# Negated maxima of the last unit added by matmuls, and a new order of TensorE's work around the last two units

**Trace summary.** The page is one execution under the profiler, slowest core; times in us unless marked ns, Lnnn a source line. Parts: engine busy times, 40 slices in busy tenths (PEclk is TensorE's granted clock), DMA queues, the critical chain, the costliest instruction groups (busy, mean ns, idle before and its releaser), DMA issues.

```text
span 190.8 us, 4074 instructions
## 1 busy us (share of the span) xinstructions
PE 164.1 (86%) x1529; PEld 113.1 (59%) x1529; DVE 122.4 (64%) x324; ACT 79.3 (42%) x156; POOL 70.2 (37%) x108
## 2 busy tenths in 40 slices
PE   6489999659989999979889999967699999999860
PEld 2168887524567677756666666423476776876440
DVE  3553864288668789999952872799567645535462
ACT  2014535320177456574759531494424432233200
POOL 1230769461061937813947201057675300000000
PEclk9859999955599999999999999999999999999998
DMA  5996799999572289728219399723398639100006
GB/s 175 266 317 260 189 200 239 209 216 220 95 294 82 88 299 308 228 74 340 74 40 372 107 359 286 194 66 106 107 255 228 197 91 287 41 3 3 0 3 220
DMA packets 16957, 34.05 MB, mean 178 GB/s; under 512 B 2792, under 2 KB 11176, under 8 KB 16936
## 3 DMA queue, kind: packets, MB, share of 16 engines
q1 hardware_dynamic: 16168, 31.14, 56.4%
q0 software_dynamic: 768, 2.62, 4.9%
HBM read 23.92 MB, written 2.36 MB: 138 GB/s over the span
## 4 chain that ended last, share of the span: by engine, by line
PE 53%; DVE 18%; DMA 9%; ACT 6%; issue 5%; POOL 5%; SPq 2%; DVEq 0%; POOLq 0%; ACTq 0%
PE pair L1040 12%; PE pair L1031 5%; DVE nm L1190 4%; PE pair L1106 4%; PE pair L803 4%; PE pair L800 3%; PE pair L757 3%; PE pair L862 3%; PE pair L888 3%; DMA b_qk<-in_bqk 3%; DMA pack<-spl 3%; DVE res L1169 3%; PE pair L836 2%; PE pair L1024 2%; DMA pack<-nmt 2%
## 5 line engine op out<-in xcount | busy, mean ns | idle before, releaser
L1190 DVE TENSOR_REDUCE nm<-pair 128x2 f32<-128x512 f32 (+1 forms) x48 | 31.9, 686 | 7.4 <-PE pair L803 7.0
L485 POOL TENSOR_SCALAR_AFFINE_SELECT pt<-pt 128x512 f32<-128x512 f32 (+1 forms) x24 | 18.8, 787 | 29.5 <-ACT pt L606 29.4
L1040 PE MATMUL pair<-y,onehot 128*128 128x256 bf16 x204 | 26.3, 273 | 1.8 <-ACT y L731 1.1
L606 ACT ACTIVATE pt<-pair 128x1024 f32<-128x1024 f32 x24 | 24.0, 1022 | 8.4 <-PE pair L836 8.1
L1040 PEld LDWEIGHTS pair<-y,onehot 128*128 128x128 bf16 x204 | 18.9, 98 | 7.3 <-issue 4.9
L800 PE MATMUL pair<-causal,id 128*128 128x256 bf16 (+1 forms) x48 | 16.9, 352 | 5.2 <-DVE nm L1190 4.7
L803 PE MATMUL pair<-pack 96*128 96x256 bf16 (+1 forms) x128 | 21.2, 276 | 0.0
L1363 DVE SCALAR_TENSOR_TENSOR yr<-pair,gate,y 128x256 f32<-128x256 f32 x16 | 7.0, 480 | 19.7 <-ACT y L731 19.7
L557 POOL DMA_INDIRECT grow<-xrow,tok_i x16 | 15.8, 987 | 7.7 <-issue 2.4
L757 PE MATMUL pair<-xnt,w_qk 128*128 128x256 f32 x64 | 17.2, 428 | 0.9 <-ACT xnt L582 0.7
L731 ACT ACTIVATE y<-pair,gate 128x256 bf16<-128x256 f32 x16 | 6.7, 470 | 22.7 <-PE pair L1106 20.3
(11 more groups left out here) (145 smaller groups left out, 290.9 us busy)
## 6 DMA issues: line engine op xcount, KB each, us to landing
w<-in_w SPq DMA_DIRECT2D x16, 768.0 KB, 5.6
w<-in_w SPq DMA_DIRECT2D x16, 384.0 KB, 6.5
pack<-spl SPq DMA_DIRECT2D x16, 256.0 KB
pack<-spl SPq DMA_DIRECT2D x16, 128.0 KB
x_sb<-in_x SPq DMA_DIRECT2D x4, 256.0 KB, 5.6
x_tok<-x_sb SPq DMA_DIRECT2D x32, 32.0 KB
xrow<-rows SPq DMA_DIRECT2D x3, 320.0 KB, 2.8
out<-x_tok SPq DMA_DIRECT2D x3, 256.0 KB, 2.5
```

Source lines behind the costliest of these rows:

```text
L485: pool.affine_select(out=v, in_=v, compare_op=ALU.is_ge, fill=0.0, base=0, pattern=[[0, 4 if j < 2 else 8], [1, P]], channel_multiplier=-1)\
L606: act.activation(pt[:, n % (2 * STP), :], ps[1 + n % 2][:, :], ACT.Exp).then_inc(exp_done, 1)
L1040: mm = pe.matmul(bank(t // 2)[:, (t % 2) * C:(t % 2 + 1) * C], onehot[:, g % 4, t * P:(t + 1) * P], y3[:, g % 4, n, :], start=False, stop= ...
L1190: dve.tensor_reduce(nm[:, u % 2, qt, h0:h0 + nh], bank(p % 2).rearrange("q (h k) -> q h k", k=w), AX.X, ALU.max, negate=True).then_inc(max ...
```

**Starting point.**

| what | value |
|---|---|
| median of 3 runs | 192.61 us (192.07 to 194.05) |
| the profiled execution's own time | 192.61 us |
| its span | 190.8 us |
| TensorE busy | 164.1 us, 86% |
| VectorE busy | 122.4 us, 64% |
| ScalarE busy | 79.3 us, 42% |
| GpSimd busy | 70.2 us, 37% |
| chain that ended last: TensorE / VectorE / DMA / ScalarE | 53% / 18% / 9% / 6% |

**Computes.**

```python
x = x + attn(layernorm(x))      # 16 heads of 16 channels, causal softmax, projection by w_proj
x = x + moe(layernorm(x))       # 64 experts, top 8 per token, capacity 32 per expert

def attn(x):
    q, k, v = split(x @ w_attn + b_attn)
    att = einsum('bhqd,bhkd->bhqk', q, k) / sqrt(D)
    att = where(causal, att, -inf)
    y = softmax(att) @ v
    return y @ w_proj + b_proj

def moe(x):
    logits = x @ router_w.T     # softmax, top 8, weights normalised
    ...                         # tokens in order per expert, those beyond 32 dropped
    h = silu(xg @ w1.T) * (xg @ v1.T)
    return scatter_add(weights * (h @ w2))
```

**Modification.** The unit u = 7 no longer sends its negated maxima by DMA into the packed queries. GpSimd makes a constant `head_rows` of 16 rows, with a one in the two rows that belong to a head, and every matmul of `scores_t(7, j)`, now of 96 rows, is followed by a 16-row matmul of `head_rows` with `nmt` that accumulates into the same columns. Its first step waits for the ScalarE copy instead of the DMA. In TensorE's order `scores_t(6, 1)` and `scores_t(6, 2)` move from behind the loop to places inside its last turn, the second ahead of `pv(5)`, and unit 7's steps follow `pv(5)`. Then comes `pv(6)`, and the two halves of the third sequence's projection, `project(2, 0)` and `project(2, 1)`, come behind `pv(6)` and behind `pv(7)`; before, both stood ahead of `pv(6)`. ScalarE's order follows: two exponentials of unit 6 move ahead of `copy_yv(5)`, and `copy_yt(5)` goes behind the second exponential of unit 7.

```diff
--- before.py
+++ after.py
@@ -98,6 +98,7 @@
         id32 = sb("id32", [P, P], F32)
         id16 = sb("id16", [P, P], BF16)
         causal = sb("causal", [P, P], BF16)
+        head_rows = sb("head_rows", [2 * HG, HG], BF16)
         before = sb("before", [P, 7, P], BF16)
         ones = sb("ones", [P, 4 * P], BF16)
         zero16 = sb("zero16", [P, P], BF16)
@@ -255,6 +256,7 @@
         s_ps, max_done = sem("s_ps"), sem("max_done")
         nmp_ready = sem("nmp_ready")
         negrow_in = [sem(f"negrow_in{n}") for n in range(2)]
+        head_ready = sem("head_ready")
         st_ps, exp_done, causal_done = sem("st_ps"), sem("exp_done"), sem("causal_done")
         pv_ps, yv_ready, yv_ps, yn_ready, yt_ps, yt_ready = (sem("pv_ps"), sem("yv_ready"), sem("yv_ps"),
                                                              sem("yn_ready"), sem("yt_ps"), sem("yt_ready"))
@@ -378,8 +380,9 @@
                 if s <= NU:
                     u = s - 1
                     sp.wait_ge(misc_free, MISC["negmax", u] + 1)
-                    sp.dma_start(pack[u // 2][KP:KP + 2, :, 0, u % 2, :], nmt[:, u % 2, :])\
-                      .then_inc(negrow_in[u % 2], 16)
+                    if u < NU - 1:
+                        sp.dma_start(pack[u // 2][KP:KP + 2, :, 0, u % 2, :], nmt[:, u % 2, :])\
+                          .then_inc(negrow_in[u % 2], 16)
                 if s == 1:
                     for b in range(B):
                         sp.wait_ge(packed[b], 16 * N_PACK)
@@ -497,6 +500,11 @@
                     pool.affine_select(out=before[:, 3:7, :], in_=before[:, 3:7, :], compare_op=ALU.is_ge, fill=0.0,
                                        base=0, pattern=[[0, 4], [1, P]], channel_multiplier=-1).then_inc(moe_const, 1)
                 elif part == 1:
+                    link(pool.memset(head_rows[:, :], 0.0))
+                    link(pool.affine_select(out=head_rows[:, :], in_=head_rows[:, :], compare_op=ALU.not_equal,
+                                            fill=1.0, base=0, pattern=[[-1, HG]], channel_multiplier=1))
+                    pool.affine_select(out=head_rows[:, :], in_=head_rows[:, :], compare_op=ALU.not_equal, fill=1.0,
+                                       base=-HG, pattern=[[-1, HG]], channel_multiplier=1).then_inc(head_ready, 1)
                     link(pool.memset(spread[:, :, :], 0.0))
                 elif part == 2:
                     pool.affine_select(out=spread[:, :, :].rearrange("e g (q c) -> e g q c", q=EG),
@@ -663,17 +671,18 @@
                 if router is not None:
                     copy_logits(router)
                 if s == NU - 1:
+                    exp_piece(STP * (NU - 2) + 1)
                     copy_negmax(NU - 1)
-                if s >= 2:
+                    exp_piece(STP * (NU - 2) + 2)
+                elif s >= 2:
                     copy_yv(s - 2)
                 if router is not None and s < NU - 1:
                     router_exps(router)
 
-            exp_piece(STP * (NU - 2) + 1)
-            exp_piece(STP * (NU - 2) + 2)
-            copy_yt(NU - 3)
+            copy_yv(NU - 3)
             exp_piece(STP * (NU - 1))
             exp_piece(STP * (NU - 1) + 1)
+            copy_yt(NU - 3)
             exp_piece(STP * (NU - 1) + 2)
             router_exps(B - 3)
             copy_yv(NU - 2)
@@ -823,7 +832,11 @@
             def scores_t(u, j):
 
                 b, g, n = u // 2, u % 2, STP * u + j
-                if j == 0:
+                by_matmul = u == NU - 1
+                if j == 0 and by_matmul:
+                    pe.wait_ge(misc_free, MISC["negmax", u] + 1)
+                    pe.wait_ge(head_ready, 1)
+                elif j == 0:
                     pe.wait_ge(negrow_in[u % 2], 16 * (u // 2 + 1))
                 if n == 0:
                     pe.wait_ge(r_ready, 4 * B)
@@ -831,14 +844,15 @@
                 if n >= 2:
                     pe.wait_ge(exp_done, n - 1)
                 o = ps[1 + n % 2]
-                if j < 2:
-                    for h in range(4):
-                        mm = pe.matmul(o[:, h * T:(h + 1) * T], k_of(b, g, 4 * j + h, 0, P, KP + 2),
-                                       q_of(b, g, 4 * j + h, 0, T, KP + 2), start=True, stop=True)
-                else:
-                    for h in range(HG):
-                        mm = pe.matmul(o[:, h * P:(h + 1) * P], k_of(b, g, h, P, T, KP + 2),
-                                       q_of(b, g, h, P, T, KP + 2), start=True, stop=True)
+                rows = KP if by_matmul else KP + 2
+                for h in range(4) if j < 2 else range(HG):
+                    head, lo = (4 * j + h, 0) if j < 2 else (h, P)
+                    w = T - lo
+                    mm = pe.matmul(o[:, h * w:(h + 1) * w], k_of(b, g, head, lo, lo + P, rows),
+                                   q_of(b, g, head, lo, T, rows), start=True, stop=not by_matmul)
+                    if by_matmul:
+                        mm = pe.matmul(o[:, h * w:(h + 1) * w], head_rows[:, head:head + 1].to_broadcast([2 * HG, P]),
+                                       nmt[:, u % 2, lo:T], start=False, stop=True)
                 mm.then_inc(st_ps, 1)
 
             def pv(u):
@@ -958,6 +972,8 @@
                 if s > 1 and proj is None:
                     scores_t(s - 1, 0)
                 scores(s, 5)
+                if s == NU - 1:
+                    scores_t(NU - 2, 1)
                 if proj is not None:
                     project(proj, 1)
                     scores_t(s - 1, 0)
@@ -965,23 +981,22 @@
                     logits(router)
                 if s == NU - 1:
                     negmax(NU - 1)
+                    scores_t(NU - 2, 2)
                 for p in range(EARLY.get(s, 0)):
                     scores(s + 1, p)
                 if s >= 2:
                     pv(s - 2)
 
-            scores_t(NU - 2, 1)
+            scores_t(NU - 1, 0)
             queries_on_partitions(NU - 3)
-            scores_t(NU - 2, 2)
+            scores_t(NU - 1, 1)
             dims_on_partitions(NU - 3)
-            scores_t(NU - 1, 0)
-            scores_t(NU - 1, 1)
+            scores_t(NU - 1, 2)
+            pv(NU - 2)
             project(B - 2, 0)
-            scores_t(NU - 1, 2)
-            project(B - 2, 1)
-            pv(NU - 2)
             pe.wait_ge(max_done, PIECES * NU)
             pv(NU - 1)
+            project(B - 2, 1)
             queries_on_partitions(NU - 2)
             transpose_xn2(B - 2)
             queries_on_partitions(NU - 1)
```

**Outcome.** Change in run time: +6.2%.

The change makes the kernel 6.25% slower: the ratio of the time after to the time before is 1.0625, 95% interval 1.0564 to 1.0686. The median is 207.54 us (203.73 to 210.93, 12 runs) beside 193.54 us (191.50 to 195.81, 12 runs) for the kernel before. Some of those executions were disturbed and are left out of the ratio, so it is smaller than the quotient of the two medians. The profiled execution took 205.65 us, with a span of 203.8 us against 190.8.

What follows compares the result with a forecast made beforehand. Between 97 and 113 us one chain through sequence 2, then sequence 3, was taken to bound the kernel. The 3.6 us delay less 0.2 won back gave 192.6 + 3.4 = 196.0 us, range 194.4 to 200.0.

Steps and rivals of the forecast that it cites:

- sixteen matmuls with as many columns as those of three steps: Unit 7's added matmuls on TensorE: priced by their columns at about 3 x 0.44 = 1.3 us.
- ended no wait of this stretch: Between 97 and 113 us: the DMA of unit 7's maxima, which the change removes, ended no wait there.
- The half projection behind the last product: Half of projection 2, 1.0 us, behind the last product: residual near 107.8 instead of 104.20, +3.6 us to the experts.
- The exponentials moved forward: ScalarE's queue, 96.9 to about 103.9 us: unit 6's earlier exponentials leave it hardly earlier; last product starts near 105.3.
- A gap of about 3 us in TensorE's work: From about 108.3 us, while VectorE normalises: clock might fall to 0.50, chance some 35%, time about 200 us.
- Later transfers meeting less traffic: Later in the kernel: 0.2 us of the 3.6 may be won back where transfers meet less traffic.

**Why the prediction was right in its direction and wrong in its size.**

**What it said.** It forecast 196.0 us, between 194.4 and 200.0, by one delay of 3.6 us in a serial chain. The added matmuls, priced at 1.3 us of TensorE's time, had no part in that sum. The kernel became 6.25% slower, 207.54 us median.

**The main cause.** The kernel lost most where 16-row matmuls alternate with 96-row ones on TensorE. The starts of neighbours are then 0.21 us apart at 256 columns, with the clock granted in full, where matmuls of 96 rows throughout have 0.11 us, and a weight load no longer runs beside the matmul ahead of it. And in that stretch, with TensorE shown busy throughout, the clock fell to 1.2 GHz at 104.7 us and stayed there to about 111.5. With the added matmuls padded with zero rows to 96 and nothing else changed on TensorE, the starts were 0.11 us apart, the clock stayed in full, the residual of the third sequence came 5.58 us sooner, and the ratio to the kernel before was 1.0365 instead of 1.0625. Of the 5.58 us, 7.39 - 3.85 = 3.54 us are the stretch of the steps themselves, most of the last one at half the clock, and 4.52 - 2.49 = 2.03 us the product and the half projection behind them at half the clock. The Trainium skill, TensorEngine Tiling (Array Packing), "Key Properties", says that a change of the tiling mode drains TensorE, and its list of modes has 32-row tiles beside the full 128 rows. The trace agrees as far as it goes: rows of 128 and 96 follow each other at 0.11 us, rows of 96 and 16 at 0.21; that a 16-row matmul runs in another mode, no run here shows. The Trainium skill, TensorE: Matmul & The Clock Gate, under "Loop structure matters more than you think", warns of idle gaps between matmuls. Here the first fall of the clock came with no gap shown: from 100 us to the fall at 104.7 TensorE is shown busy all the time.

**The failed step** is the term "sixteen matmuls with as many columns as those of three steps, about 3 x 0.44 = 1.3 us". It priced a matmul by its columns, and then left the 1.3 us out of the sum, with the last product waiting for ScalarE and GpSimd alone. Measured, the sixteen cost 5.66 us at the residual: it came 20.32 us behind the start of the transposes of the second sequence's rows, a point ahead of all changed matmuls, and 14.66 us with the new order but the maxima still sent by DMA. ScalarE waited 4.5 us for them, and the last product started 5.65 us later than with that order alone. When they have the row count of their neighbours, they and the dropped DMA together cost next to nothing there (14.74). That the clock might fall here was not among the cases.

**The other steps.**

- The DMA that the change removes "ended no wait of this stretch". That held for the old order. In the new order with the DMA kept, the first step of the last unit waited 0.69 us for it, but the residual came no later than with the matmuls padded to 96 rows (14.66 and 14.74 us behind the point named above). The dropped DMA let the last unit's first step start 0.76 us sooner by the same point, and the added matmuls took that back even at the right row count. So the removal bought nothing at the end.
- The half projection behind the last product delays the residual by 3.6 us. The mechanism was right and the size nearly so: with the new order alone the residual came 3.86 us later, and with the projection put back ahead of the products 3.14 us of it were gone.
- The exponentials moved forward don't bring the products forward. Right: with the new order alone the last product started 0.1 us sooner by the same point.
- A gap of about 3 us in TensorE's work might lower the clock, with 35%, for a time of about 200 us. It did, at about 118 us, and from the residual to the last projection took 8.19 us instead of 6.91: 1.28 us, where the forecast had put about 4.
- Later transfers meeting less traffic might give 0.2 us back. Nothing came back. Behind the start of the experts' counts the changed kernel took 1.55 us more than before, with the clock in full and one gather of rows of 4.86 us on its chain. Kernels without the added matmuls took 67.1 us there like the kernel before, those with them 68.7 to 69.7 us. In all of the latter but the changed kernel itself the clock fell in the expert stage, in or up to 2.3 us behind a gap of 1.3 to 1.4 us in TensorE's work. The kernels without them have such a gap too, of 1.2 to 1.3 us, and kept the clock. With one profile each, whether the added matmuls bring this on or the moment of the gap does stays open.

**The sum by the traces.** 13.0 us between the two spans: 5.66 from the alternation of row counts with the clock fall beside it (the full change less the kernel with the new order alone), 3.86 from the order, 1.28 between the residual and the last projection, where the clock fell behind the gap, 1.55 in the expert stage, and 0.64 ahead of the changed matmuls and order, where single executions differ anyway. The division of the first two terms depends on which comes first: with the 16-row matmuls in the old order the residual came 7.44 us later than before, and the new order then adds only 2.08. With the matmuls padded to 96 rows and both halves of the projection ahead of the products the ratio to before was 1.0117 (1.0012 to 1.0222), with neither 1.0625.

**What to carry to other kernels.**

A matmul of few rows put between matmuls of many (here 16 between 96) is not priced by its columns: pad its rows with zeros to those of its neighbours, or, where the sums allow that order, group it with its like (here they didn't), and look at the distance between starts rather than at busy time. Work that another engine's serial chain waits for belongs ahead of work that only has to be done some time, even where the engine that does both is busy either way. A stretch of such alternation, or one in which TensorE waits for a serial chain, should be checked for the granted clock behind it, and priced with it.

**What the runs showed of the hardware that was not expected.**

- At 256 columns and full clock, matmuls of 96 rows and 16 rows in turn start 0.21 us apart; of 96 rows throughout, 0.11 us. With four of each in a row, they start 0.11 us apart inside either run, and 0.20 to 0.21 us apart at a change. At 128 columns and full clock the interval is 0.056 us with 96 rows throughout and 0.15 to 0.16 in turn. So a change adds about 0.10 us at either width, an estimate from these intervals; a weight load takes 0.09 to 0.10 us there, and each starts with its own matmul instead of beside the one ahead.
- The clock fell at 104.7 us with TensorE shown busy in every slice since 100 us, in the changed kernel, and at about 105.8 us with the 16-row matmuls in the old order. It stayed in full from 100 to 112 us in the kernels without the alternation.
- Four kernels have the same gap of 3.3 us in TensorE's work ahead of the transposes of the third sequence's rows. In or up to 1.6 us behind it the clock fell in three: the changed kernel, the one with the new order alone (0.50 from 114 us), and the one with the 16-row matmuls grouped. It did not with the added matmuls padded to 96 rows, as its windows show:

```profile
112.00:114.00 2.00, 0.00 (x0) 0.00 (x0) 1.63 (x9) 0.00 (x0) 0.70 (x1) 1.00 0.02 4
114.00:116.00 2.00, 1.61 (x13) 1.38 (x13) 1.93 (x11) 0.90 (x2) 0.00 (x0) 1.00 0.75 204
```

So a gap of that length is a risk and not a certainty, and the fall was worth 1.2 us between the new order alone and the padded kernel: the fourth sequence's projection came 22.76 and 21.58 us behind the start of the transposes of the second sequence's rows, with nearly the same residual.
